# Cross attention: a group's first maximum goes ahead of the addition of the turned maxima, and the turn of the maxima goes behind the group's first score

## The chip, the core and the metric

The kernel runs on one core of one Trainium2 chip. The metric is the device time of one execution in microseconds (us), as the median of several runs. A core has a matrix engine (TensorE, in the rows PE for its matmuls and PEld for the loads of its stationary operand), VectorE (DVE), ScalarE (ACT), GpSimd (POOL) and SyncE (SP), which here only issues transfers. Each engine works through its own list of instructions in order, and the lists are tied together by semaphores.

## The reference, cut to what matters

The program is a decoder of two layers on 16 sequences of 112 tokens and 256 channels. Each layer has a mixing part, a cross attention and a feed-forward part. Both cross attentions attend from the 112 tokens to 375 context rows, with 16 heads of 16 channels:

```python
energy = jnp.einsum('nqhd,nkhd->nhqk', q, k)
energy = jnp.where(mask == 0, jnp.float32(-1e+20), energy)
attention = jax.nn.softmax(energy / jnp.sqrt(jnp.float32(E)), axis=3)
out = jnp.einsum('nhql,nlhd->nqhd', attention, v).reshape(N, Lq, E)
return out @ Wo.T + bo
```

The second layer's cross attention has the same form with biases on q, k and v and another mask. All arithmetic is in float32.

## The kernel before, in words

The order of every engine is written out by hand. One cross attention runs over 16 sequences in 64 groups of four heads: group Q = 4 n + q holds the heads 4 q to 4 q + 3 of sequence n. The functions `cross_pe`, `cross_act`, `cross_dve` and `cross_pool` are each one loop over 69 steps. In step s, TensorE works on the scores of group s, on the turned scores of group s - 1 and on the values of group s - 2.

**TensorE, one step (L1705 to L1746).** `scores` (L1529) multiplies queries and keys of the four heads. Each head uses 32 of the array's 128 rows, so that the four lie side by side in the array; the result is tokens by context, 112 x 375, one PSUM bank for each head. A float32 matmul is two instructions in the trace, so the four heads are eight. `maxima` (L1538) turns a 112 x 128 tile that holds the negative maxima of the group before. `early` then does a piece of a neighbouring sequence's projections: for q = 0 the second half of the keys (L1585), for q = 1 values (L1600), for q = 2 queries and values (L1611, L1600), for q = 3 the next sequence's first half of the keys (L1585). `turned` (L1551) computes the scores of the group before a second time, now with context on the partitions, from queries that carry the maximum in an extra channel. `apply` (L1568) multiplies the exponentials with the values. `late` (L1648, L1657, L1666, L1594) does a piece of the output or of the next normalization.

**VectorE, one step (L1883 to L1947).** For q = 1 it first adds an output, for q = 3 it first normalizes an output. Then `less_maximum` (L1854) adds the turned maxima to the queries, `maximum` (L1845) takes the masked maximum of head 0 and of head 1, `weights` (L1864) masks an exponential, and the maxima of heads 2 and 3 follow with pieces of the next sequence's normalization between them.

**What ties them.** The maximum of head r waits for that head's score (`S`). `scores` waits, for heads 0 and 1, until the maxima of heads 2 and 3 of the group before have been taken, because they share PSUM banks (`max`). `maxima` waits for all four maxima of its group. `less_maximum` waits for the turn (`max_T`), and `turned` waits for `less_maximum` (`qx`) and for the maxima of heads 0 and 1 of the group after (`max`), whose banks it overwrites. ScalarE takes the exponentials of the turned scores (L1759), GpSimd and VectorE mask them (L1960, L1864).

Of the kernel before, what the change touches and what calls it, by code (L numbers as in the profile page):

```python
# [1500 lines left out]
def cross_pe(pe, k, s, l):  # L1501
    ps, w, base = k.ps, k.xw[l], l * B
    last = QUADS * (base + B) - 1

    def scores(seq, q):
        n, m, z = base + seq, q // 2, q % 2
        Q = 4 * n + q
        if q == 0:
            pe.wait_ge(s["k_sb"], 4 * n + 2)
            pe.wait_ge(s["qz"], n + 1)  # L1510
            if n == B:
                pe.wait_ge(s["V"], 2 * n + 1)
        elif q == 1:
            pe.wait_ge(s["V"], 2 * n + 1)
            if n == B:
                pe.wait_ge(s["attn_x"], 2 * NG)
        elif q == 2:
            pe.wait_ge(s["k_sb"], 4 * n + 4)
        if seq == 0 and q == 1:
            pe.wait_ge(s["k_sb"], 4 * n + 4)  # L1520
        for r in range(4):
            if Q == 0 and r == 1:
                pe.wait_ge(s["k_sb"], 4)
            if r < 2 and Q:
                pe.wait_ge(s["max"], 4 * Q - 1 + r)
            elif r >= 2 and Q >= 2:
                pe.wait_ge(s["exp"], 4 * Q - 9 + r)
            rows = slice(32 * r, 32 * r + 32)
            pe.matmul(ps[0:T, score_bank(Q, r), 0:S2], k.Qz[n % 2][rows, z, m, :], k.Kx[n % 2][rows, z, m, :],  # L1529
                      start=True, stop=True).then_inc(s["S"], 1)  # L1530
# [174 lines left out]
    for step in range((B + 1) * QUADS + 1):  # L1705
        seq, q = quad_at(step)
        before, b_q = quad_at(step - 1)
        ago, a_q = quad_at(step - 2)
        if step == 1:
            values_first()  # L1710
        if is_sequence(seq):
            scores(seq, q)
        if is_sequence(before):
            maxima(before, b_q)
        if step:
            early(seq, q)
        if is_sequence(before):
            turned(before, b_q)
        if (seq, q) == (B, 1):
            pe.wait_ge(s["exp"], (l + 1) * B * XH)  # L1720
            if l == 0:
                expert_pe(pe, k, s, 0, 0)
            else:
                pe.wait_ge(s["w_ffn"], 64)
                pe.wait_ge(s["lnT_dve"], LN_FFN + KD)
                ffn_pe_gate(pe, k, s, 0, 0)
        if is_sequence(ago):
            apply(ago, a_q)
        if (seq, q) == (B, 1):
            if l == 0:  # L1730
                expert_pe(pe, k, s, 0, 1)
                gating_pe(pe, k, s, 0, 11)
            else:
                ffn_pe_gate(pe, k, s, 0, 1)
        late(seq, q)
        if (seq, q) == (B, 2):
            if l == 0:
                gating_pe(pe, k, s, 0, 12)
                expert_pe(pe, k, s, 0, 2)
            else:  # L1740
                ffn_pe_gate(pe, k, s, 0, 2)
        elif (seq, q) == (B, 3):
            if l == 0:
                expert_pe(pe, k, s, 0, 3)
            else:
                ffn_pe_gate(pe, k, s, 0, 3)  # L1746
# [83 lines left out]
def cross_dve(dve, k, s, l):  # L1830
    ps, base = k.ps, l * B

    def maximum(seq, q, r):

        n = base + seq
        Q = 4 * n + q
        if q == 0 and r == 0:
            dve.wait_ge(s["mask"], n + 1)
        if r == 0 and Q >= 2:
            dve.wait_ge(s["max_T"], Q - 1)  # L1840
        if 4 * Q + r >= 2:
            dve.wait_ge(s["max"], 4 * Q + r - 1)
        dve.wait_ge(s["S"], 4 * Q + r + 1)
        at = 32 * r + (XD if q % 2 == 0 else 0)
        dve.tensor_tensor_reduce(k.masked[r % 2], ps[0:T, score_bank(Q, r), 0:S2], k.mask_add[n % 2], -1.0, 3.0e38, ALU.add, ALU.min,  # L1845
                                 k.neg_max[:, q % 2, at:at + 1]).then_inc(s["max"], 1)

    def less_maximum(seq, q):
        n, m, z = base + seq, q // 2, q % 2
        Q = 4 * n + q  # L1850
        dve.wait_ge(s["max_T"], Q + 1)
        if Q >= 2:
            dve.wait_ge(s["ST"], 4 * (Q - 1))
        dve.tensor_tensor(k.Qx[Q % 2], k.Qz[n % 2][:, z, m, :], ps[:, turned_bank(Q, 0), NC * T:(NC + 1) * T], ALU.add).then_inc(s["qx"], 1)  # L1854

    def weights(seq, q):

        n = base + seq
        Q = 4 * n + q
        if q == 0:  # L1860
            dve.wait_ge(s["mask_W"], n + 1)
        dve.wait_ge(s["exp"], 4 * Q + 4)
        P = k.PTx[(4 * Q + 3) % RING][0:CK]
        dve.tensor_tensor(P, P, k.mask_W[n % 2], ALU.min).then_inc(s["weights0"], 1)  # L1864

    def normalize(seq):
        n = base + seq
        o_ps = heads_of(ps[0:T, 7, :])
        dve.wait_ge(s["c_oT"], n + 1)
        dve.reciprocal(k.inv, o_ps[:, :, XD]).then_inc(s["inv"], 1)  # L1870
        dve.wait_ge(s["inv"], n + 1)
        if n:
            dve.wait_ge(s["onT_ps"], n)
        dve.tensor_tensor(heads_of(k.on), o_ps[:, :, 0:XD], k.inv.unsqueeze(2).to_broadcast([T, XH, XD]),
                          ALU.mult).then_inc(s["on"], 1)

    def add_output(seq):
        n = base + seq
        dve.wait_ge(s["o_proj"], n + 1)
        dve.wait_ge(s["x_bias"], n + 1)  # L1880
        dve.tensor_tensor(k.x[:, seq, :], k.x[:, seq, :], ps[0:T, 7, 0:D], ALU.add).then_inc(s["c_x"], 1)

    for step in range((B + 1) * QUADS + 1):  # L1883
        seq, q = quad_at(step)
        before, b_q = quad_at(step - 1)
        ago, a_q = quad_at(step - 2)
        if q == 1 and is_sequence(seq - 2) and seq < B:
            add_output(seq - 2)
        if q == 3 and is_sequence(seq - 1):
            normalize(seq - 1)  # L1890
        if is_sequence(before):
            less_maximum(before, b_q)
        if is_sequence(seq):
            maximum(seq, q, 0)
            maximum(seq, q, 1)
        if is_sequence(ago):
            weights(ago, a_q)
        if l and (seq, q) in ((B - 1, 2), (B - 1, 3)):
            ln_copy(dve, k, s, LN_FFN, q - 2, 7, k.xT[:, q - 2, :], "lnT_dve")
        if is_sequence(seq):  # L1900
            maximum(seq, q, 2)
        if q == 0 and seq and is_sequence(seq + 1):
            cross_norm_dve(dve, k, s, l, seq + 1, 0)
        if q == 1 and is_sequence(seq + 1):
            cross_norm_dve(dve, k, s, l, seq + 1, 1)
        if is_sequence(seq):
            maximum(seq, q, 3)
        if step == 0:
            cross_norm_dve(dve, k, s, l, 1, 0)
        if q == 1 and is_sequence(seq + 1):  # L1910
            context_sum(dve, k, s, base + seq + 1)
        elif q == 2 and is_sequence(seq + 1):
            mask_weights(dve, k, s, l, seq + 1)
        if l == 0:
            if (seq, q) == (B - 1, 0):
                gating_dve(dve, k, s, 0, 0)
            elif (seq, q) == (B - 1, 1):
                gating_dve(dve, k, s, 0, 1)
            elif (seq, q) == (B - 1, 3):
                gating_dve(dve, k, s, 0, 3)  # L1920
            elif (seq, q) == (B, 0):
                dve.wait_ge(s["w_moe"], 64)
                for piece in (5, 6, 7):
                    gating_dve(dve, k, s, 0, piece)
            elif (seq, q) == (B, 1):
                gating_dve(dve, k, s, 0, 8)
                add_output(seq - 2)
                for piece in (9, 10):
                    gating_dve(dve, k, s, 0, piece)
            elif (seq, q) == (B, 2):  # L1930
                gating_dve(dve, k, s, 1, 0)
            elif (seq, q) == (B, 3):
                gating_dve(dve, k, s, 0, 13)
                gating_dve(dve, k, s, 1, 1)
        elif (seq, q) == (B - 1, 0):
            ln_dve_stats(dve, k, s, LN_FFN, 0)
        elif (seq, q) == (B - 1, 1):
            dve.wait_ge(s["xnT"], 2 * B)
            ln_dve_scale(dve, k, s, LN_FFN, 0)
        elif (seq, q) == (B, 1):  # L1940
            add_output(seq - 2)
        elif (seq, q) == (B, 2):
            dve.wait_ge(s["w_ffn"], 64)
            ffn_dve_gate(dve, k, s, 0, 0)
        elif (seq, q) == (B, 3):
            ffn_dve_gate(dve, k, s, 0, 1)
    add_output(B - 1)  # L1947
# [977 lines left out]
```

## Time and profile before

| what | value |
|---|---|
| runs, median (lowest to highest) | 1869.5 us (1869.06 to 1873.52), 3 runs |
| the profiled execution: its own time | 1868.54 us |
| the profiled execution: its span, first to last instruction | 1867.2 us |
| mean granted TensorE clock in it | 0.984 of full speed |
| busy share of the span: PE, PEld, DVE, ACT, POOL | 96%, 70%, 64%, 37%, 35% |
| first cross attention, first to last score | 553.4 to 858.0 us |
| second cross attention, first to last score | 1050.7 to 1359.0 us |

The profiled execution lies 1.3 us above its span and about 1 us below the median. A row of the timeline gives the start, the length, the engine, the line, the operation, what it wrote and read, the shape, and the number of neighbouring instructions of one kind that were merged; in brackets it has the idle time of that engine ahead of it and what ended that time. "issue" means that the profile shows nothing that the engine waited for. The ends of matmuls are modelled, so consecutive matmuls overlap in the rows; the start of the next load is the surer mark.

### The profile page before, as it was taken

What the parts mean: (1) busy time and instruction counts of PE and PEld (TensorE: products, weight loads), DVE (VectorE), ACT (ScalarE), POOL (GpSimd) and SP (SyncE); (2) the same over time, 40 slices, a digit from 0 to 9 for tenths busy, and PEclk for the clock granted to TensorE, in tenths of its full rate; (3) what the DMA queues carried; (4) which work ended last, traced back from release to release, by engine and by line L of the source; (5) the groups of instructions that cost most, each with busy time, mean ns of one, the idle gap of its engine ahead of it and who ended that gap; (6) DMA issues with size and microseconds to landing.
All of it is one profiled execution on the core that took longest, in us unless ns stands there. A gap on an engine that the chain in (4) does not pass through costs nothing.

```text
span 1867.2 us, 39141 instructions
## 1 busy us (share of the span) xinstructions
PE 1796.4 (96%) x14764; PEld 1301.2 (70%) x14764; DVE 1188.1 (64%) x3209; ACT 692.4 (37%) x1812; POOL 655.4 (35%) x694
## 2 busy tenths in 40 slices
PE   6789999999989999999999999999999999999999
PEld 5457777776766666665445666666659979799698
DVE  4778888887657777777766676777764234243332
ACT  2234444443435555553001456565532122122221
POOL 2524444243226676664000366666624000000000
PEclk7989999999989999999999999999999999999999
DMA  6222212221031111110000010010040000000000
GB/s 202 48 42 42 45 30 42 41 37 26 13 118 52 34 45 37 33 44 12 1 1 1 11 33 23 22 32 22 12 181 1 8 3 1 11 1 1 11 1 10
DMA packets 106953, 61.94 MB, mean 33 GB/s; under 512 B 79944, under 2 KB 102800, under 8 KB 106000
## 3 DMA queue, kind: packets, MB, share of 16 engines
q1 hardware_dynamic: 106624, 59.39, 12.0%
q8 instruction: 119, 1.95, 0.4%
q14 instruction: 66, 0.54, 0.1%
q10 hardware_dynamic: 144, 0.06, 0.0%
HBM read 53.91 MB, written 5.51 MB: 32 GB/s over the span
## 4 chain that ended last, share of the span: by engine, by line
PE 79%; DVE 6%; issue 5%; POOL 5%; ACT 2%; DMA 2%; SPq 1%; DVEq 0%; ACTq 0%; POOLq 0%
PE ps L2515 18%; PE ps L1529 6%; PE ps L588 6%; PE ps L1551 5%; PE ps L2387 5%; PE ps L2047 5%; PE ps L1600 4%; PE ps L1568 4%; PE ps L2593 3%; PE ps L704 2%; POOL w L560 2%; PE ps L1585 2%; PE ps L1666 2%; PE ps L1538 2%; PE ps L1611 1%
## 5 line engine op out<-in xcount | busy, mean ns | idle before, releaser
L1960 POOL TENSOR_TENSOR h_w<-h_w 125x336 int32<-125x336 int32 x384 | 335.3, 902 | 205.1 <-ACT h_w L1759 205.1
L1845 DVE CUSTOM_DVE_ANT_0 h_w<-ps,h_w 112x375 f32<-112x375 f32 x512 | 262.7, 542 | 0.3 <-issue 0.3
L922 DVE SCALAR_TENSOR_TENSOR big_b<-ps,taps,big_b 128x444 f32<-128x444 f32 (+2 forms) x288 | 193.9, 674 | 55.6 <-ACT big_b L804 43.8
L1759 ACT ACTIVATE h_w<-ps 125x336 f32<-125x336 f32 x512 | 196.5, 464 | 21.9 <-PE ps L1551 21.7
L276 POOL TENSOR_TENSOR rstd<-var_eps,minus_half 112x4 f32<-112x4 f32 x12 | 12.2, 1016 | 406.5 <-DVE var_eps L263 406.5
L1551 PEld LDWEIGHTS ps<-h_w 32*125 32x125 f32 x3072 | 97.8, 184 | 68.6 <-issue 67.8
L1551 PE MATMUL ps<-h_w 32*125 32x112 f32 x3072 | 118.7, 283 | 12.4 <-DVE h_w L1845 8.3
L1529 PE MATMUL ps<-h_w 32*112 32x375 f32 x1024 | 121.0, 522 | 0.9 <-DVE h_w L1845 0.7
L588 PE MATMUL ps<-h_w,kq_w 128*128 128x448 f32 x256 | 112.3, 564 | 5.5 <-DVE h_w L942 5.5
L2047 PE MATMUL ps<-expert_w,big_a 128*112 128x512 f32 x256 | 113.6, 595 | 0.0
L1854 DVE TENSOR_TENSOR h_w<-h_w,ps 128x112 f32<-128x112 f32 x128 | 34.8, 272 | 121.6 <-PE ps L1538 121.6
L588 PE MATMUL ps<-h_w,w 128*128 128x448 f32 x256 | 110.1, 553 | 0.0
L1568 PE MATMUL ps<-h_w 125*32 125x112 f32 (+1 forms) x3072 | 100.4, 263 | 0.5 <-POOL h_w L1960 0.4
L2387 PE MATMUL ps<-xT,w 128*128 128x448 f32 x256 | 97.7, 540 | 1.1 <-DVE big_a L2402 1.1
L1112 POOL TENSOR_TENSOR big_a<-big_a,minus_upto 112x448 f32<-112x448 f32 x32 | 36.4, 1136 | 144.0 <-ACT big_a L812 137.4
L2158 DVE SCALAR_TENSOR_TENSOR x<-ps,small,x 112x256 f32<-112x256 f32 x128 | 61.9, 483 | 37.0 <-PE ps L2047 33.8
L1864 DVE TENSOR_TENSOR h_w<-h_w 125x336 f32<-125x336 f32 x128 | 83.4, 652 | 2.5 <-ACT h_w L1759 2.4
L2047 PEld LDWEIGHTS ps<-expert_w,big_a 128*112 128x112 f32 x256 | 43.9, 177 | 57.5 <-issue 48.5
L2387 PEld LDWEIGHTS ps<-xT,w 128*128 128x128 f32 x256 | 48.3, 190 | 46.6 <-issue 44.8
L1568 PEld LDWEIGHTS ps<-h_w 125*32 125x32 f32 (+1 forms) x3072 | 69.5, 109 | 15.6 <-issue 1.2
L2515 PE MATMUL ps<-big_b,h_w 128*128 128x224 f32 x384 | 79.1, 353 | 0.0
L2515 PE MATMUL ps<-big_a,h_w 128*128 128x224 f32 x384 | 78.5, 352 | 0.0
(362 smaller groups left out, 3682.6 us busy)
## 6 DMA issues: line engine op xcount, KB each, us to landing
h_w<-in_h SPq DMA_DIRECT2D x2, 4096.0 KB, 17.6
kq_w<-in_ctxT SPq DMA_DIRECT2D x16, 375.0 KB, 3.7
h_w<-in_ctxT SPq DMA_DIRECT2D x16, 375.0 KB, 3.8
big_a<-decays SPq DMA_DIRECT2D x16, 196.0 KB, 3.1
w<-decays SPq DMA_DIRECT2D x16, 196.0 KB, 3.1
h_w<-in_mask SPq DMA_DIRECT2D x16, 164.1 KB
h_w<-in_maskT SPq DMA_DIRECT2D x16, 164.1 KB
kq_w<-in_kq_w SPq DMA_DIRECT2D x8, 256.0 KB, 3.1
```

The costliest lines, as they stand in the source:

```text
L588: ins = pe.matmul(ps[:, bank, 0:GT], w[:, c, :], c_in[:, c, :], start=(c == 0), stop=(c == KD - 1))
L922: dve.scalar_tensor_tensor(p3(dst)[:, :, i:], p3(ps[:, bank, 0:GT])[:, :, 0:T - i], k.taps[:, h, n, TAPS - 1 - i:TAPS - i], p3(dst)[:, :, ...
L1529: pe.matmul(ps[0:T, score_bank(Q, r), 0:S2], k.Qz[n % 2][rows, z, m, :], k.Kx[n % 2][rows, z, m, :], start=True, stop=True).then_inc(s["S" ...
L1551: ins = pe.matmul(ps[0:CK, turned_bank(Q, r), c * T:(c + 1) * T], k.Kx[n % 2][rows, z, m, c * CK:(c + 1) * CK], k.Qx[Q % 2][rows, :], star ...
L1568: ins = pe.matmul(ps[32 * r:32 * r + 32, 6, q * T:(q + 1) * T], k.Vx[n % 2][0:rows, c, 4 * q + r, :], k.PTx[(4 * Q + r) % RING][0:rows, c ...
L1759: act.activation(k.PTx[(4 * Q + r) % RING][0:CK], ps[0:CK, turned_bank(Q, r), 0:NC * T], ACT.Exp).then_inc(s["exp"], 1)
L1845: dve.tensor_tensor_reduce(k.masked[r % 2], ps[0:T, score_bank(Q, r), 0:S2], k.mask_add[n % 2], -1.0, 3.0e38, ALU.add, ALU.min, k.neg_max[ ...
L1864: dve.tensor_tensor(P, P, k.mask_W[n % 2], ALU.min).then_inc(s["weights0"], 1)
L1960: pool.tensor_tensor(P.bitcast(I32), P.bitcast(I32), k.mask_W[n % 2], ALU.mult).then_inc(s["weights"], 1)
L2047: ins = pe.matmul(ps[0:T, bank, :], k.moe_xT[g % 2][:, c, j * T:(j + 1) * T], k.expert_w[:, c, e * D:(e + 2) * D], start=(c == 0), stop=(c ...
L2387: ins = pe.matmul(k.ps[:, 2 + 2 * n + m % 2, 0:GT], k.w12[:, n, c, m * 128:(m + 1) * 128], k.xT[:, c, :], start=(c == 0), stop=(c == KD - 1))
L2515: ins = pe.matmul(ps[:, product_bank(p, m), FIRST_HALF], lhsT, rhs, start=(c == 0), stop=(c == QT - 1))
```

## The change

The body of the step is reordered on two engines; no instruction that computes is added or removed. On TensorE, `scores` takes the list of heads that it is to do. It is called for head 0, then `maxima` turns the maxima of the group before, then `scores` is called for heads 1 to 3. The waits at the head of `scores` (`k_sb`, `qz`, `V`) are issued a second time by the second call. On VectorE, the maximum of head 0 goes ahead of `less_maximum`.

```diff
-    def scores(seq, q):
+    def scores(seq, q, heads):
...
-        for r in range(4):
+        for r in heads:
...
         if is_sequence(seq):
-            scores(seq, q)
+            scores(seq, q, (0,))
         if is_sequence(before):
             maxima(before, b_q)
+        if is_sequence(seq):
+            scores(seq, q, (1, 2, 3))
         if step:
             early(seq, q)
...
+        if is_sequence(seq):
+            maximum(seq, q, 0)
         if is_sequence(before):
             less_maximum(before, b_q)
         if is_sequence(seq):
-            maximum(seq, q, 0)
             maximum(seq, q, 1)
```

## Rows read from the trace of the kernel before

**Rows 1.** The page of the profile: its parts 1 and 4.

```profile
PE 1796.4 (96%) x14764; PEld 1301.2 (70%) x14764; DVE 1188.1 (64%) x3209; ACT 692.4 (37%) x1812; POOL 655.4 (35%) x694
...
PE 79%; DVE 6%; issue 5%; POOL 5%; ACT 2%; DMA 2%; SPq 1%; DVEq 0%; ACTq 0%; POOLq 0%
```

**Rows 2.** Both cross attentions: stretch, length, busy PE, PEld, DVE, ACT, POOL, clock, DMA.

```profile
553.40:858.00 304.60, 298.51 (x4125) 193.47 (x4124) 223.68 (x776) 163.22 (x414) 201.38 (x230) 0.99 0.16 49
1050.70:1359.00 308.30, 297.18 (x4129) 192.42 (x4130) 223.22 (x777) 177.21 (x459) 200.74 (x229) 1.00 0.09 24
```

**Rows 3.** Waits of the first cross attention: total us, times, longest us.

```profile
DVE h_w L1854 <- PE ps L1538: 60.0, 62, 1.9
...
PEld ps L1551 <- issue: 32.2, 62, 1.1
...
PE ps L1551 <- DVE h_w L1845: 2.8, 13, 1.0
```

**Rows 4.** Timeline of a group with q = 0: start us, us, engine, line.

```profile
707.94 0.29 PEld L1529 LDWEIGHTS ps<-h_w 32*112 32x112 f32 x8
707.94 0.90 PE L1529 MATMUL ps<-h_w 32*112 32x375 f32 x8
...
708.77 0.14 PEld L1538 LDWEIGHTS ps<-ident,h_w 112*128 112x128 f32 x1 [0.54 <-issue]
708.77 0.31 PE L1538 MATMUL ps<-ident,h_w 112*128 112x112 f32 x1
...
708.92 1.44 PE L1585 MATMUL ps<-kq_w,xk 128*128 128x375 f32 x4
709.12 0.27 DVE L1854 TENSOR_TENSOR h_w<-h_w,ps 128x112 f32<-128x112 f32 x1 [1.88 <-PE ps L1538]
709.34 0.55 DVE L1845 CUSTOM_DVE_ANT_0 h_w<-ps,h_w 112x375 f32<-112x375 f32 x1
...
709.81 0.54 DVE L1845 CUSTOM_DVE_ANT_0 h_w<-ps,h_w 112x375 f32<-112x375 f32 x1
...
710.48 0.77 PEld L1551 LDWEIGHTS ps<-h_w 32*125 32x125 f32 x24 [0.72 <-issue]
```

**Rows 5.** Timeline of two scores that ran alone, and what followed them.

```profile
568.71 0.17 PEld L1529 LDWEIGHTS ps<-h_w 32*112 32x112 f32 x1
...
569.52 0.14 PEld L1538 LDWEIGHTS ps<-ident,h_w 112*128 112x128 f32 x1 [0.54 <-issue]
...
563.98 0.17 PEld L1529 LDWEIGHTS ps<-h_w 32*112 32x112 f32 x1
...
564.79 0.14 PEld L1538 LDWEIGHTS ps<-ident,h_w 112*128 112x128 f32 x1 [0.54 <-issue]
```

**Rows 6.** Timeline of TensorE: the scores' second passes, two passes of the keys.

```profile
708.35 0.49 PE L1529 MATMUL ps<-h_w 32*112 32x375 f32 x4
...
709.25 0.48 PE L1585 MATMUL ps<-kq_w,xk 128*128 128x375 f32 x1
...
709.57 0.48 PE L1585 MATMUL ps<-kq_w,xk 128*128 128x375 f32 x1
```

**Rows 7.** Timeline of weight loads: turns of two and of four, then scores.

```profile
702.92 0.41 PEld L1648 LDWEIGHTS ps<-ident,big_b 128*112 128x112 f32 x4 [0.17 <-issue]
...
703.50 0.29 PEld L1529 LDWEIGHTS ps<-h_w 32*112 32x112 f32 x8 [0.17 <-issue]
...
707.60 0.20 PEld L1657 LDWEIGHTS ps<-ident,big_b 112*128 112x128 f32 x2 [0.17 <-issue]
```

**Rows 8.** Timeline of a group with q = 3: keys, then turned scores.

```profile
704.48 1.49 PE L1585 MATMUL ps<-kq_w,xk 128*128 128x375 f32 x4
...
706.00 0.77 PEld L1551 LDWEIGHTS ps<-h_w 32*125 32x125 f32 x24 [0.63 <-issue]
```

**Rows 9.** Timeline of the turned scores behind values and queries.

```profile
701.35 0.74 PEld L1551 LDWEIGHTS ps<-h_w 32*125 32x125 f32 x24 [0.33 <-issue]
...
715.94 0.74 PEld L1551 LDWEIGHTS ps<-h_w 32*125 32x125 f32 x24 [0.33 <-issue]
```
## The prediction, made before the changed kernel ran

> **What bounds the kernel now.** Read the page first: TensorE is busy for 96% of the span and carries 79% of the chain that ended last [rows 1]. Such a mean hides stages, so the second view is that of the windows: in the two cross attentions TensorE is busy for 298.51 of 304.60 us and 297.18 of 308.30 us at a granted clock of 0.99 and 1.00, while VectorE works for about 223 us in each [rows 2]. What TensorE does there sets the time, unless its "busy" covers waits. The third view is the waits [rows 3]. VectorE stands idle for 60.0 us ahead of its addition (L1854), 62 times, until the turn (L1538) is done. That is the idle time that the reordering fills. But TensorE in its turn waits for VectorE's maxima (L1845) only 2.8 us in 13 places. The 32.2 us ahead of the turned scores (L1551), put down to "issue", must be taken apart, since they could be drain or a wait. Three rows do it: behind values (q = 1) and behind queries and values (q = 2) the gap is 0.33 us, the same each time [rows 9]. A gap that doesn't change with the data is no wait for VectorE. Behind keys it is 0.72 and 0.63 us [rows 4, 8], and part of that is a wait, worked out below.
>
> **The change on TensorE.** It splits one packed group of four scores into one score, the turn, and three scores. Each step that has both a group and a group before it is split: 63 in each cross attention, 126 in all. I measure from load to load, because ends of matmuls are modelled.
>
> The four heads now take 708.77 - 707.94 = 0.83 us, and the work of `early` begins 708.92 - 708.77 = 0.15 us after the turn's load [rows 4]. So today it is 0.98 us from the first score's load to the first matmul of `early`.
>
> What one head costs alone, the trace happens to show, at the start of the first cross attention, where a fourth score started late: 569.52 - 568.71 = 0.81 us and 564.79 - 563.98 = 0.81 us [rows 5]. One head costs what four cost. The reason lies in the passes: the second pass starts 0.41 us after the first (708.35 against 707.94), a pass of 375 columns on the full array repeats after 709.57 - 709.25 = 0.32 us [rows 4, 6], and 0.83 - 0.41 - 0.32 = 0.10 us remain before the turn can load. So the array streams 375 columns twice for any number of heads in it, with 0.09 us of bare load in front and 0.10 us of emptying behind. The three remaining heads then take between 0.81 and 0.83 us, I take 0.82.
>
> The Trainium skill would make it cheaper. "TensorE: Matmul & The Clock Gate", section "Measured speedup vs the span model", gives 3.07 times for four 32-row tiles against four in turn, so a lone score would be 3.07 x 0.83 / 4 = 0.64 us, an estimate from that page, and the sum below 126 x 0.17 = 21 us smaller, near 1961 us. The trace's two lone scores, at 0.81 us, disagree, and the sum goes by them.
>
> The turn now stands between scores. Two turns ahead of scores take 707.94 - 707.60 = 0.34 us, four (of 128 columns) 703.50 - 702.92 = 0.58 us [rows 4, 7], so one more costs 0.12 us and a lone one 0.34 - 0.12 = 0.22 us. It can't be under the 0.15 us that it takes ahead of keys, nor over the 0.34 us of two. I take 0.22.
>
> The first load of `early` is hidden behind the turn today. Behind three scores it lies bare: 0.09 us, as ahead of the scores (bounds: nothing, and a whole load, 0.17 us [rows 5]).
>
> From the first score's load to `early`'s first matmul it will then be 0.81 + 0.22 + 0.82 + 0.09 = 1.94 us, against 0.98: 0.96 us more for each step, 126 x 0.96 = 121 us. Nothing that TensorE does later in the step is shortened by it. The waits at the head of `scores` that are issued twice cost nothing: they are satisfied by the first call, and the sequencer works ahead under 0.8 us of streaming. If it did not, four short waits a sequence would be the price, within the bounds above.
>
> **What is given back.** The stalls ahead of the turned scores vanish if VectorE now comes first. For q = 0 the fourth pass of the keys starts one pass after 709.57 and ends at 709.57 + 2 x 0.32 = 710.21; with 0.10 us to empty, TensorE could load at 710.31, and it loads at 710.48 [rows 4]: a stall of 0.17 us. For q = 3 the last pass starts at 704.48 + 1.49 - 0.48 = 705.49, TensorE could load at 705.91 and loads at 706.00 [rows 6, 8]: 0.09 us. There are 30 split steps of each, so 30 x 0.17 + 30 x 0.09 = 8 us are to be had; q = 1 and q = 2 have none [rows 9]. Between nothing and 15 us is possible, as the first steps of each cross attention stall more.
>
> **The change on VectorE.** The maximum of head 0 fills the wait, and `less_maximum` stands behind it. Counted from the first score's load: the score's modelled end lies 0.90 us behind its load [rows 4], and VectorE starts 709.12 - 709.08 = 0.04 us behind the end of what it waits for, so head 0 is worked on from about 0.92 to 1.47 us. The turn is ready at 0.81 + 0.31 + 0.04 = 1.16, so `less_maximum` runs at 1.47 instead of 1.16: later than it could, but it is not what comes last. That is the maximum of head 1, whose score loads at 0.81 + 0.22 = 1.03 and is ready at 1.95. With 0.55 us for it, and 0.13 us from its end to TensorE's load (today it ends at 709.81 + 0.54 = 710.35, the load is at 710.48 [rows 4]), `turned` may start at 2.63 us, against 710.48 - 707.94 = 2.54 us today. So the early maximum gains `turned` nothing: head 1 now comes 1.03 us later, and it eats the whole head start. TensorE, however, arrives from four passes of keys only at 1.94 + 4 x 0.32 + 0.10 = 3.32 us, so it does not wait: a margin of 0.69 us. Behind the later maxima on VectorE are a mask, two more maxima and pieces of normalization, which wait for nothing new. VectorE's 223 us of work in 304.60 us leave it room, and a longer step leaves it more. ScalarE and GpSimd have 163 to 201 us of work in the same stretch [rows 2]. No transfer is moved past another.
>
> **The sum.** 1868.5 us for the profiled execution, plus 121, less 8: 1981.5. The median of the runs stands 1 us above that execution, so I predict 1982 us, 6% slower.
>
> **The rivals.**
>
> *A new wait behind head 1.* The place is the wait of `turned` for the second maximum of the next group. It decides once that maximum reaches TensorE later than 3.32 us after the first load, which takes more than 0.69 us beyond my count, say from VectorE being held by an output addition or a normalization ahead of head 0. At 0.2 us a step beyond that it is 25 us more: 2007 us. For it speaks that VectorE starts its chain with these pieces for q = 1 and q = 3; against it that it has idle time in every step today [rows 3].
>
> *A lone score is cheap.* If a head cost its share, 0.83 / 4 = 0.21 us, the split would add 0.21 + 0.22 + 0.62 + 0.09 - 0.98 = 0.16 us a step, 20 us, less 8: 1881 us, near the edge of what counts as slower. Two lone scores at 0.81 us speak against it [rows 5]; for it only that both are from the start of a stage.
>
> *A lone score sheds its edges.* If the load of 0.09 us and the emptying of 0.10 us overlapped with other work, a lone score would cost its two passes, 2 x 0.32 = 0.64 us, and the split 0.17 us less a step: 1982 - 21 = 1961 us. The page named above would have it so; the two lone scores show both edges, and the turn behind each of them waited 0.54 us for its load, as behind four [rows 4, 5].
>
> *Faster.* The loop from VectorE's maxima to `turned` and back is what paces the step, and the idle time before L1854 lies on it. Filling it with head 0's maximum takes 0.55 us from each step, 126 x 0.55 = 69 us: 1800 us. This needs TensorE to reach `turned` at least 0.55 us before VectorE in every step, and lone scores that cost nothing. It reaches it 0.17 and 0.09 us before in half the steps and not at all in the rest, so the most that VectorE's head start can return is the 8 us above.
>
> **How the numbers follow.** The forecast has 0.80, the score without edges 0.05 (inside the range), the new wait 0.06, the cheap score 0.06, faster 0.03. The forecast's own bounds: with the low ends together (turn 0.15, early load 0, three heads 0.81) it is 0.79 us a step, 100 us, less 15: 1954 us. With the high ends (turn 0.34, load 0.17, three heads 0.83) it is 1.17 us, 147 us and nothing back: 2016. All ends at once are unlikely, so the range goes from 1955 to 2003 us; it leaves out the cheap score, the faster case, half of the new wait and the top of my own bounds, under 2 in 10. A change of 0.3%, 5.6 us, is about what a measurement of this kernel can tell from none. Slower by more than that: 0.95, with most of the cheap score in it; within it 0.02; faster 0.03.
>
> **What would show it.** In the changed profile L1529's rows should come as two loads and six loads a step, about 1.0 us apart, with the turn between. The step from the scores of q = 3 to those of q = 0, now 707.94 - 703.50 = 4.44 us [rows 4, 7], should become 4.44 + 0.96 - 0.09 = 5.31 us; the gap ahead of L1551 behind keys should shrink to about 0.5 us, and VectorE's wait should move from L1854 to the maximum of head 1. The prediction is wrong if lone scores in mid-stage take well under 0.8 us, if the gaps ahead of L1551 grow (the new wait), or if the granted clock leaves 0.99 to 1.00 in these stretches.

## The result, and the profile after

The changed kernel takes 1974.89 us (median of 4 runs, 1972.25 to 1978.69) against 1870.55 us for the kernel before on the same chip: a ratio of 1.0557, 95% interval 1.0533 to 1.0581. It is 5.6% slower; the forecast was 1982 us. Its profiled execution took 1976.46 us, 107.9 us more than that of before.

The page of the changed kernel, its parts 1 and 4:

```profile
PE 1913.7 (97%) x14764; PEld 1338.6 (68%) x14764; DVE 1189.9 (60%) x3209; ACT 691.3 (35%) x1812; POOL 654.2 (33%) x694
...
PE 83%; DVE 4%; POOL 4%; issue 3%; DMA 2%; ACT 2%; SPq 1%; ACTq 0%; DVEq 0%; POOLq 0%
```

TensorE's share rises from 96% to 97% and its share of the chain from 79% to 83%, while VectorE's busy time stays nearly as it was, 1189.9 us against 1188.1 [rows 1]. The windows of the two cross attentions, with the columns of [rows 2]:

```profile
554.40:911.60 357.20, 354.88 (x4126) 210.71 (x4125) 224.71 (x776) 162.99 (x414) 200.36 (x229) 0.99 0.13 41
1105.90:1465.00 359.10, 352.49 (x4126) 209.64 (x4125) 224.03 (x777) 176.81 (x459) 200.24 (x229) 1.00 0.07 20
```

TensorE's busy time grew by 56 and 55 us, and the stretches by 53 and 51 us. VectorE, ScalarE and GpSimd did the same work as before, within about 1 us each. The granted clock is 0.99 and 1.00 of full speed, as before. The waits of the first cross attention, which answer to [rows 3]:

```profile
DVE h_w L1847 <- PE ps L1529: 91.2, 124, 2.3
...
PEld ps L1551 <- issue: 27.0, 62, 0.7
```

VectorE no longer waits ahead of its addition in this stretch (60.0 us before); it now waits 91.2 us ahead of its maxima, in 124 places, two in each step. The idle time that the reordering was to fill has moved and grown. Ahead of the turned scores TensorE's idle time fell from 32.2 to 27.0 us. One step with q = 0, which answers to [rows 4]:

```profile
752.80 0.27 PEld L1529 LDWEIGHTS ps<-h_w 32*112 32x112 f32 x2 [0.17 <-issue]
...
758.04 0.27 PEld L1529 LDWEIGHTS ps<-h_w 32*112 32x112 f32 x2
758.04 0.88 PE L1529 MATMUL ps<-h_w 32*112 32x375 f32 x2
...
758.85 0.14 PEld L1538 LDWEIGHTS ps<-ident,h_w 112*128 112x128 f32 x1 [0.54 <-issue]
...
759.10 0.28 PEld L1529 LDWEIGHTS ps<-h_w 32*112 32x112 f32 x6
759.10 0.55 DVE L1847 CUSTOM_DVE_ANT_0 h_w<-ps,h_w 112x375 f32<-112x375 f32 x1 [2.30 <-PE ps L1529]
...
759.57 0.27 DVE L1856 TENSOR_TENSOR h_w<-h_w,ps 128x112 f32<-128x112 f32 x1
759.92 0.93 PEld L1585 LDWEIGHTS ps<-h_w,xk 128*128 128x128 f32 x4 [0.54 <-issue]
...
760.12 0.55 DVE L1847 CUSTOM_DVE_ANT_0 h_w<-ps,h_w 112x375 f32<-112x375 f32 x1 [0.29 <-PE ps L1529]
...
761.38 0.74 PEld L1551 LDWEIGHTS ps<-h_w 32*125 32x125 f32 x24 [0.53 <-issue]
...
762.23 0.54 PEld L1568 LDWEIGHTS ps<-h_w 125*32 125x32 f32 x24
```

Read the loads. The first row is the lone score of the step before, the others are one step. The lone score takes from 758.04 to 758.85, 0.81 us; the turn 0.25; the three scores 0.82, to 759.92; then the keys' load lies bare. The gap ahead of the turned scores is 0.53 us, and it is the same for q = 3. No wait for VectorE is left in it: head 1's maximum ends at 760.12 + 0.55 = 760.67, well ahead of 761.38. What is left is taken for drain, the time in which TensorE empties: more work on VectorE leaves it at 0.53 us (below). VectorE takes head 0's maximum at 759.10, adds at 759.57, and then waits again, 0.29 us, until 760.12, for head 1.

### The profile page after: what moved, and what is told of

It is laid out like the page before. It is cut to its first block, busy times and chain, and to the rows that moved or that the text cites. A ratio compares the mean times of both kernels' runs of the same rounds, so it can differ in the third digit from the quotient of the medians.

```text
span 1975.2 us, 39239 instructions
## 1 busy us (share of the span) xinstructions
PE 1913.7 (97%) x14764; PEld 1338.6 (68%) x14764; DVE 1189.9 (60%) x3209; ACT 691.3 (35%) x1812; POOL 654.2 (33%) x694
## 4 chain that ended last, share of the span: by engine, by line
PE 83%; DVE 4%; POOL 4%; issue 3%; DMA 2%; ACT 2%; SPq 1%; ACTq 0%; DVEq 0%; POOLq 0%
PE ps L2518 17%; PE ps L1529 10%; PE ps L588 5%; PE ps L2390 5%; PE ps L2050 5%; PE ps L1551 5%; PE ps L1600 4%; PE ps L1585 4%; PE ps L1568 4%; PE ps L2596 3%; PE ps L704 2%; POOL w L560 2%; PE ps L1666 2%; PE ps L1611 2%; PE ps L1538 2%
## 5 line engine op out<-in xcount | busy, mean ns | idle before, releaser
L1847 DVE CUSTOM_DVE_ANT_0 h_w<-ps,h_w 112x375 f32<-112x375 f32 x512 | 273.1, 544 | 180.6 <-PE ps L1529 180.6
L1529 PE MATMUL ps<-h_w 32*112 32x375 f32 x1024 | 226.6, 522 | 0.9 <-DVE h_w L1847 0.7
L1529 PEld LDWEIGHTS ps<-h_w 32*112 32x112 f32 x1024 | 69.8, 170 | 40.6 <-issue 18.7
L1866 DVE TENSOR_TENSOR h_w<-h_w 125x336 f32<-125x336 f32 x128 | 75.7, 591 | 2.5 <-ACT h_w L1761 2.4
```

## The experiments

VectorE's half, TensorE's half, the two calls and the turn ahead of all scores were run beside one set of runs of the kernel before (median 1869.33 us), the other four beside another (1870.36 us). Each ratio is to its own set.

| run | median us | ratio to before | 95% interval |
|---|---|---|---|
| the change | 1974.89 | 1.0557 | 1.0533 to 1.0581 |
| VectorE's half alone | 1860.95 | 0.9955 | 0.9941 to 0.9968 |
| TensorE's half alone | 1977.01 | 1.0572 | 1.0554 to 1.0591 |
| the two calls, no turn between | 1869.22 | 1.0002 | 0.9993 to 1.0011 |
| heads 0, 1, turn, heads 2, 3 | 1979.60 | 1.0570 | 1.0550 to 1.0590 |
| the change, head 0 on 188 columns | 1939.02 | 1.0363 | 1.0347 to 1.0378 |
| the turn ahead of all four scores | 1912.81 | 1.0230 | 1.0216 to 1.0244 |
| the change, more work on VectorE | 1976.50 | 1.0567 | 1.0551 to 1.0582 |
| before, the same more work on VectorE | 1922.24 | 1.0274 | 1.0258 to 1.0289 |

**TensorE's half alone.** The edit on VectorE is undone:

```diff
-        if is_sequence(seq):
-            maximum(seq, q, 0)
         if is_sequence(before):
             less_maximum(before, b_q)
         if is_sequence(seq):
+            maximum(seq, q, 0)
             maximum(seq, q, 1)
```

> TensorE's half of the change alone; VectorE keeps its order of before. Theory 1: all of the cost is here, and head 1's maximum, which waits for its own score, comes at the same moment in either order of VectorE: 1975 us, within 6 us. Theory 2: VectorE's order was the cost, so most of the 106 us goes: under 1920 us. If the early maximum of head 0 had given something back in the changed kernel, this one is slower than it by up to 0.3 us a step, 2010 us.

It took 1977.01 us, the same as the whole change within the intervals. A step with q = 3 in its timeline, from the lone score's load:

```profile
758.45 0.27 PEld L1529 LDWEIGHTS ps<-h_w 32*112 32x112 f32 x2 [0.17 <-issue]
...
759.62 0.27 DVE L1856 TENSOR_TENSOR h_w<-h_w,ps 128x112 f32<-128x112 f32 x1 [0.34 <-PE ps L1538]
759.81 0.54 DVE L1847 CUSTOM_DVE_ANT_0 h_w<-ps,h_w 112x375 f32<-112x375 f32 x1
...
760.54 0.55 DVE L1847 CUSTOM_DVE_ANT_0 h_w<-ps,h_w 112x375 f32<-112x375 f32 x1 [0.18 <-PE ps L1529]
```

VectorE is in its old order, the addition first, and head 0's maximum follows at 759.81. Head 1's maximum starts at 760.54, 2.09 us behind the first load, and in the changed kernel at 760.12 - 758.04 = 2.08 us. Either order gives head 1 the same moment, because its score comes then. So the early maximum of head 0 gives nothing that can be measured to the changed kernel, and the whole loss is TensorE's half.

**VectorE's half alone.** The same four lines, applied to the kernel before, whose TensorE keeps the four scores together:

```diff
+        if is_sequence(seq):
+            maximum(seq, q, 0)
         if is_sequence(before):
             less_maximum(before, b_q)
         if is_sequence(seq):
-            maximum(seq, q, 0)
             maximum(seq, q, 1)
```

> VectorE's half of the change alone; TensorE keeps its order of before. Theory 1 (the split of the four scores on TensorE costs, VectorE's idle time lies off the path): no split, so none of the 106 us is paid; the maxima of heads 0 and 1 are both done about 0.13 us earlier than before, which can only take from the stalls ahead of the turned scores behind keys, 30 x 0.13 + 30 x 0.09 = 7 us: about 1864 us, 1861 to 1871. Theory 2 (VectorE's new order makes the turned scores late, and that is the slowdown): slower than before, up to 1975 us. Rival (VectorE's idle time lies on the path): 0.35 us or more a step, under 1830 us.

It took 1860.95 us, 8.4 us less than before, at the low end of what was expected: faster than both kernels, and well short of the 69 us that it would have saved had VectorE's idle time been on the path. Its timeline for q = 0; the first row is ScalarE's second and third exponential of two groups before:

```profile
706.35 0.80 ACT L1759 ACTIVATE h_w<-ps 125x336 f32<-125x336 f32 x2
...
706.71 0.41 PEld L1529 LDWEIGHTS ps<-h_w 32*112 32x112 f32 x8
...
707.66 0.14 PEld L1538 LDWEIGHTS ps<-ident,h_w 112*128 112x128 f32 x1 [0.54 <-issue]
...
707.77 0.55 DVE L1845 CUSTOM_DVE_ANT_0 h_w<-ps,h_w 112x375 f32<-112x375 f32 x1 [1.75 <-PE ps L1529]
...
708.42 0.54 DVE L1845 CUSTOM_DVE_ANT_0 h_w<-ps,h_w 112x375 f32<-112x375 f32 x1
...
709.19 0.74 PEld L1551 LDWEIGHTS ps<-h_w 32*125 32x125 f32 x24 [0.53 <-issue]
```

Head 1's maximum ends at 708.42 + 0.54 = 708.96, 2.25 us behind the first score's load, where before it took 710.35 - 707.94 = 2.41 us [rows 4]. The gap ahead of the turned scores is 0.53 us where it was 0.72. But the eight loads of the scores now take 0.41 us instead of 0.29, and the turn loads 707.66 - 706.71 = 0.95 us behind the first instead of 0.83. The fourth head's load comes at 706.85, 0.05 us behind the end of ScalarE's second exponential (706.80), which `scores` waits for, and so it is in nearly every step with q = 0: of the 0.19 us that VectorE gives back, ScalarE takes 0.12 again. The waits of its first cross attention:

```profile
DVE h_w L1845 <- PE ps L1529: 55.1, 61, 1.9
...
PEld ps L1551 <- issue: 25.5, 59, 0.7
```

VectorE still waits 55.1 us, now for the first score instead of the turn. TensorE's gaps ahead of the turned scores go from 32.2 us to 25.5, with 1.9 us more now put down to VectorE's addition. Once they are at their 0.53 us of drain, nothing more is to be had there.

**The two calls alone.** The scores are called twice, with nothing between, and the turn stays behind both; VectorE as before:

```diff
             scores(seq, q, (0,))
+            scores(seq, q, (1, 2, 3))
         if is_sequence(before):
             maxima(before, b_q)
-        if is_sequence(seq):
-            scores(seq, q, (1, 2, 3))
```

> Two calls of the scores, for head 0 and for heads 1 to 3, with nothing between them and the turn behind both; VectorE as before. It has the repeated waits of the changed kernel and not its split. Theory 1: the four heads still run side by side, no cost: 1870 us, within 4 us. If the repeated waits hold TensorE up between head 0 and head 1, up to 0.1 us a step: 1882 us.

1869.22 us, no change (0.9993 to 1.0011). Its eight loads run together again, and the turn loads 0.83 us behind the first of them:

```profile
708.21 0.29 PEld L1529 LDWEIGHTS ps<-h_w 32*112 32x112 f32 x8
...
709.04 0.14 PEld L1538 LDWEIGHTS ps<-ident,h_w 112*128 112x128 f32 x1 [0.54 <-issue]
```

The waits issued twice cost nothing that can be measured.

**Two heads and two.** Does the price depend on which heads stand alone?

```diff
-            scores(seq, q, (0,))
+            scores(seq, q, (0, 1))
...
-            scores(seq, q, (1, 2, 3))
+            scores(seq, q, (2, 3))
```

> As the changed kernel, but heads 0 and 1 stand ahead of the turn and heads 2 and 3 behind it. Theory 1: a group costs the same 0.81 to 0.83 us for any number of heads, so two and two cost what one and three cost: 1975 us, within 6 us. Rival (the price goes by the heads in a group, or the second wait for head 1's maximum is what costs): it changes by some tenths of a us a step; as head 1's score comes 1 us earlier, the turned scores could start earlier too, and if they were what is late it would fall by 30 us or more.

1979.60 us, with an interval that overlaps that of the change. The timeline of a step with q = 1:

```profile
748.15 0.27 PEld L1529 LDWEIGHTS ps<-h_w 32*112 32x112 f32 x4 [0.34 <-issue]
...
748.96 0.14 PEld L1538 LDWEIGHTS ps<-ident,h_w 112*128 112x128 f32 x1 [0.54 <-issue]
...
749.21 0.27 PEld L1529 LDWEIGHTS ps<-h_w 32*112 32x112 f32 x4
...
750.02 1.59 PEld L1600 LDWEIGHTS ps<-xv,kq_w 128*125 128x125 f32 x8 [0.54 <-issue]
```

Two heads take 748.96 - 748.15 = 0.81 us and the next two 750.02 - 749.21 = 0.81 us. One, two, three or four heads cost the same, 0.81 to 0.83 us. Here head 1's score comes as early as head 0's, and the time doesn't fall, so TensorE was not waiting for head 1.

**A shorter lone score.** Head 0's score covers 188 columns of the 375:

```diff
+            cols = S2 if r else 188
-            pe.matmul(ps[0:T, score_bank(Q, r), 0:S2], k.Qz[n % 2][rows, z, m, :], k.Kx[n % 2][rows, z, m, :],
+            pe.matmul(ps[0:T, score_bank(Q, r), 0:cols], k.Qz[n % 2][rows, z, m, :], k.Kx[n % 2][rows, z, m, 0:cols],
```

> As the changed kernel, but the lone score of head 0 covers 188 of the 375 context rows (the rest of its scores is left out). Theory 1: the lone group's cost is two passes over its columns, so each pass loses half of 0.315 us, 0.31 us a step over 126 steps, 39 us: 1936 us, 1930 to 1942. Rival (the cost of a split is the change between turns and scores, loads and emptying, whatever runs): no change, 1975 us.

1939.02 us, 36 us under the change. Its loads in a step with q = 3 (the first two rows) and in the next, with q = 0 (L1530 is the score, L1539 the turn, L1586 the keys, one line further down here; the row of ScalarE is three exponentials):

```profile
744.46 0.27 PEld L1530 LDWEIGHTS ps<-h_w 32*112 32x112 f32 x2 [0.17 <-issue]
744.96 0.14 PEld L1539 LDWEIGHTS ps<-ident,h_w 112*128 112x128 f32 x1 [0.23 <-issue]
...
748.71 1.13 ACT L1762 ACTIVATE h_w<-ps 125x336 f32<-125x336 f32 x3
...
749.39 0.27 PEld L1530 LDWEIGHTS ps<-h_w 32*112 32x112 f32 x2
...
749.95 0.14 PEld L1539 LDWEIGHTS ps<-ident,h_w 112*128 112x128 f32 x1 [0.29 <-issue]
...
750.20 0.28 PEld L1530 LDWEIGHTS ps<-h_w 32*112 32x112 f32 x6
...
751.02 0.93 PEld L1586 LDWEIGHTS ps<-h_w,xk 128*128 128x128 f32 x4 [0.54 <-issue]
```

With q = 3 the lone score takes 744.96 - 744.46 = 0.50 us instead of 0.81, the 0.31 us less that were forecast from two halved passes; with q = 1 and q = 2 it is the same in all but the first and last steps. With q = 0 it is 749.95 - 749.39 = 0.56 us, because the turn then waits for something else: its load follows the end of ScalarE's third exponential, 748.71 + 1.13 = 749.84, by 0.11 us in every step with q = 0. The rest of the step is as it was. 96 steps at 0.31 us and 30 at 0.25 us come to 37 us, and the two runs differ by 36. So the lone group's price is its two passes, 0.31 us each, and about 0.81 - 0.62 = 0.19 us of edges, as the prediction had it, and not a fixed cost of a change between turns and scores.

**More work on VectorE, after and before.** Three additions into a scratch tile ahead of the addition, in the changed kernel and in the kernel before:

```diff
+        for i in range(3):
+            dve.tensor_tensor(k.filler[:, i, :], k.Qz[n % 2][:, z, m, :], ps[:, turned_bank(Q, 0), NC * T:(NC + 1) * T], ALU.add)
         dve.tensor_tensor(k.Qx[Q % 2], ...
```

> As the changed kernel, with three more additions into a scratch tile ahead of the addition on VectorE, some 0.65 us a step of useless work between the maxima of heads 0 and 1. Theory 1: TensorE reaches the turned scores about 0.57 us after VectorE lets them, and a third of a us was idle on VectorE: nothing or nearly nothing, 1975 to 1985 us. Theory 2 (VectorE paces the turned scores): 0.3 to 0.65 us a step, 2015 to 2055 us.

> As the kernel before, with the same three additions ahead of its addition on VectorE. There the addition starts the chain that ends at the turned scores, with a stall of 0.09 to 0.2 us already behind keys and about 0.3 us of room behind values and queries. Theory 1: 0.65 us for the 60 steps with keys and about 0.3 us for the others, 39 + 20 us: 1930 us, 1910 to 1950. If VectorE has room in the kernel before as well: 1870 us.

In the changed kernel it costs nothing that can be measured (1976.50 us); in the kernel before it costs 52 us. First the changed kernel with it, a step with q = 0:

```profile
759.59 0.63 DVE L1858 TENSOR_TENSOR filler<-h_w,ps 128x112 f32<-128x112 f32 x3
...
760.13 0.27 DVE L1859 TENSOR_TENSOR h_w<-h_w,ps 128x112 f32<-128x112 f32 x1
760.31 0.55 DVE L1848 CUSTOM_DVE_ANT_0 h_w<-ps,h_w 112x375 f32<-112x375 f32 x1
...
761.39 0.74 PEld L1552 LDWEIGHTS ps<-h_w 32*125 32x125 f32 x24 [0.53 <-issue]
```

The extra 0.63 us end at 760.22, head 1's maximum starts at 760.31 instead of 760.12 above, and the turned scores load with the same 0.53 us gap. Then the kernel before with it, a step with q = 1:

```profile
727.17 0.63 DVE L1856 TENSOR_TENSOR filler<-h_w,ps 128x112 f32<-128x112 f32 x3 [0.65 <-PE ps L1539]
...
728.37 0.55 DVE L1846 CUSTOM_DVE_ANT_0 h_w<-ps,h_w 112x375 f32<-112x375 f32 x1
...
729.04 0.77 PEld L1552 LDWEIGHTS ps<-h_w 32*125 32x125 f32 x24 [0.57 <-issue]
729.07 0.92 PE L1552 MATMUL ps<-h_w 32*125 32x112 f32 x24 [0.19 <-DVE h_w L1846]
```

Here the turned scores wait for head 1's maximum, which ends at 728.92, even behind the long work of q = 1. So VectorE was close to the bound before, and after it has room: most of the extra work falls into its idle time, and head 1's maximum moves by 0.19 us only. The split bought slack on an engine that held the turned scores up by little, with time of the engine that sets the end.

**The turn ahead of all scores.** It comes early and the four scores stay together; VectorE as before:

```diff
-        if is_sequence(seq):
-            scores(seq, q)
         if is_sequence(before):
             maxima(before, b_q)
+        if is_sequence(seq):
+            scores(seq, q)
```

> The turn stands ahead of all four scores instead of behind the first; VectorE as before. The addition comes early as the change wanted, and the scores stay together. Theory 1 (what costs is that the four are parted, not that the turn is moved): no extra group of 0.8 us; a turn behind other full-array work and a bare load ahead of the early work come to about 0.06 us a step more, 7 us, and the stalls behind keys go, 8 to 12 us less. The turn must wait for the third exponential of two groups before, which may cost up to 0.3 us in half the steps, 19 us. About 1870 us, 1860 to 1890. Rival (moving the turn out of its place costs, wherever it goes): 0.2 us a step or more for its own load and emptying on top, over 1895 us.

1912.81 us: outside the range of theory 1 and in that of its rival, so the number alone would speak for the rival. The timeline, around a turn with q = 0, shows a wait:

```profile
740.67 1.13 ACT L1759 ACTIVATE h_w<-ps 125x336 f32<-125x336 f32 x3
...
741.01 0.20 PEld L1657 LDWEIGHTS ps<-ident,big_b 112*128 112x128 f32 x2 [0.17 <-ACT h_w L1407]
...
741.91 0.14 PEld L1538 LDWEIGHTS ps<-ident,h_w 112*128 112x128 f32 x1 [0.70 <-issue]
741.94 0.29 PE L1538 MATMUL ps<-ident,h_w 112*128 112x112 f32 x1 [0.52 <-ACT h_w L1759]
742.16 0.29 PEld L1529 LDWEIGHTS ps<-h_w 32*112 32x112 f32 x8
...
742.99 0.93 PEld L1585 LDWEIGHTS ps<-h_w,xk 128*128 128x128 f32 x4 [0.54 <-issue]
...
744.45 0.74 PEld L1551 LDWEIGHTS ps<-h_w 32*125 32x125 f32 x24 [0.53 <-issue]
```

The first row is three exponentials, the second the load of the work ahead. The turn's own work takes 742.16 - 741.91 = 0.25 us and the scores 742.99 - 742.16 = 0.83 us, and the turned scores load with no wait. But the turn, whose load could come 0.20 us behind that of L1657 (the length of its two loads), loads 0.90 us behind it: ScalarE's third exponential of two groups before, from the run that starts at 740.67 and takes 1.13 us for three, is late, and the profile names ScalarE (0.52 us) as what ended the wait. That exponential ends at 740.67 + 1.13 = 741.80, 0.11 us ahead of the turn's load, and in all 126 steps of this trace the turn loads 0.11 to 0.12 us behind that end: ScalarE decides when the turn starts, in every step. The expectation gave this wait 0.3 us in half the steps. In the first cross attention the idle time ahead of the turn was 0.33 us (q = 3), 0.70 us (q = 0), 0.20 us (q = 1) and 0.42 us (q = 2), in the second 0.62 us for q = 3 and the same for the others; it comes to 64 us in both, and the two stretches grew by 42 us. Part of that idle time may be drain and not a wait, so what the turn costs by its place alone stays open; a kernel with the turn ahead and without that wait was not tried.

## Why the prediction was right

**What bounds it: right.** The prediction read TensorE's 298.51 of 304.60 us as real work and VectorE's 60.0 us of waiting as off the path. VectorE's half alone bears it out: the wait ahead of the addition is gone, most of it comes back ahead of head 0's maximum (55.1 us), and 8.4 us are gained and not 69.

**The lone score: right.** Forecast 0.81 us from two late scores at the start of a stage; measured 0.81 us in mid-stage, in the change and with two heads. The estimate of 0.64 us by the Trainium skill ("TensorE: Matmul & The Clock Gate", section "Measured speedup vs the span model") was not met: streaming and edges of a group were both paid. The rivals with a cheap score and without edges fall by this row, and the shorter lone score shows the two parts.

**The turn and the other terms: slightly small.** Forecast 0.22 us for the lone turn, measured 0.25; three scores 0.82, measured 0.82; the bare load 0.09, which fits. The extra of a step is 0.81 + 0.25 + 0.82 + 0.09 - 0.98 = 0.99 us, against 0.96 forecast: 125 us over 126 steps instead of 121. Steps with q = 1 and q = 2, which had no stall to give back, grew by 0.98 to 0.99 us in the median.

**What is given back: the term that was mis-sized.** The forecast had 0.17 us for q = 0 and 0.09 us for q = 3, 8 us in all. Steps with q = 0 grew by 0.76 us and steps with q = 3 by 0.80 and 0.78 us in the two cross attentions, so 0.23 and 0.19 to 0.21 us came back, some 13 us over 60 steps. Three things were missed, each a few hundredths of a us. The gap behind keys without a wait is 0.53 us, where the forecast's marks left 0.55 and 0.54 (0.72 less 0.17, 0.63 less 0.09). When the turned scores had to wait, their own loads came bare as well: in the trace of before they took 711.36 - 710.48 = 0.88 us, after it is 762.23 - 761.38 = 0.85 us. And for q = 3 the load of the keys itself came 704.44 - 704.33 = 0.11 us behind the turn's in the trace of before, so that it lay bare in part; behind three scores this wait is gone. The rows of before:

```profile
704.33 0.14 PEld L1538 LDWEIGHTS ps<-ident,h_w 112*128 112x128 f32 x1 [0.54 <-issue]
...
704.44 0.93 PEld L1585 LDWEIGHTS ps<-kq_w,xk 128*128 128x128 f32 x4
...
711.36 0.54 PEld L1568 LDWEIGHTS ps<-h_w 125*32 125x32 f32 x24
```

The first and last steps of each cross attention, which had longer stalls of their own, gave another 6 us; in the last two of each the gap ahead of the turned scores fell from 1.14 to 1.19 us to 0.48 or 0.49. The last split step of each lies behind the last score, where the stretch has ended, and grew by 0.25 us only. From the first to the last score the two stretches grew by 52.5 and 50.8 us, 103 us, and 5 us lie outside them, at the start, between them and at the end. Beyond the 0.5 us of the two last steps that part was not traced to a cause; the first score came at 553.4 to 556.8 us in the ten kernels profiled, whose program is the same up to there. So the forecast missed by 5 us in the profiled execution (1981.5 against 1976.46) and by 7 us in the median, with misses that partly cancel: too little for the step (4 us) and nothing for the time outside the stretches (4 us), against too little given back (5 us for q = 0 and q = 3, some 8 us at the first and last steps). That the sum came so close is in part luck; the mechanism and the largest term are not.

**VectorE's order: right in what decides, off in a size.** Head 1's maximum eats the head start, as forecast: it starts 2.08 us behind the first load, where 1.95 was forecast, and the run with TensorE's half alone shows the same moment. The miss is the signal: the prediction took 0.04 us from a score's modelled end to VectorE's start, and it was 759.10 - 758.92 = 0.18 us for head 0 and 0.15 us for head 1. Head 1 then lets the turned scores go at 2.08 + 0.55 + 0.13 = 2.76 us, and TensorE arrives at 761.38 - 758.04 = 3.34: the margin of 0.69 us was 0.58, still enough; the run with more work on VectorE used 0.19 us of it at no cost. The rival with a new wait falls. Of the signs named in advance, the split loads, the 0.53 us gap and the step from q = 3 to q = 0 (forecast 5.31, measured 758.04 - 752.80 = 5.24 us) came; VectorE's wait did not move to head 1 alone but to heads 0 and 1, 124 places.

## What to carry to other kernels

Matmuls that lie side by side in the array are one piece of work: here one, two, three or four scores took the same 0.81 to 0.83 us, so taking one out to start something earlier cost that whole time again on TensorE. Before filling a long wait on one engine, look at how long the engine that sets the end waits for it; here VectorE waited about 60 us in each stretch, and taking it away from the addition gained 8 us in the whole kernel. When a change has two halves, time each alone: here one gained 0.45% and the other lost 5.7%.

## What the runs showed of the hardware

VectorE starts 0.18 us (head 0) and 0.15 us (head 1) after the modelled end of a score that it waits for, where a turn had shown 0.04 us; modelled ends are no sure measure of when a result is seen. A single turn set between two groups of scores takes 0.25 us, 0.03 us more than the difference of four turns and two had given. A lone score of half the columns takes the 0.50 us that two halved passes would give, and 0.56 us only where the turn behind it waits for ScalarE. A turn that ScalarE holds up loads 0.11 us behind the profiled end of the exponential that it waits for, in all 126 steps of the run with the turn ahead.
